# Graph attention: two of eight tile pairs gathered without the adding DMA, their edge terms added by DVE

## What was changed

Of every eight pairs, two (numbers 4 and 6) are gathered by a DMA that doesn't add. For these ACT fills nothing; PE makes their edge terms one step before they are needed, and DVE adds them to keys and values out of PSUM. `edge_order` gives the order in which PE now makes the edge terms, `place` a pair's position in it, `plains` the number of such pairs before one. Moreover DVE's other work within a step is put in another order: the two window adds stand before and after the sum by head, the rescaling of `acc` comes at the end of the step, and the block numbers are read one step earlier.

```diff
+        def plain(p):
+            return p % 8 in (4, 6)
+        def plains(p):
+            return sum(plain(i) for i in range(p))
+        def edge_order():
+            order = [p for p in range(AHEAD + 1) if not plain(p)]
+            for p in range(ET // 2):
+                order += [n for n in (p + AHEAD + 1,) if n < ET // 2 and not plain(n)]
+                order += [n for n in (p + 1,) if n < ET // 2 and plain(n)]
+            return order, {p: j for j, p in enumerate(order)}
...
 # GpSimd
-                            if t % 2 == 0:
-                                pool.wait_ge(filled, t // 2 + 1)
-                            nc.gpsimd.indirect_dma_start(out=kv[:, t % UB, :], ..., compute_op=ALU.add).then_inc(g_ready[t % UB], 16)
+                            if plain(p):
+                                if t % 2 == 0 and t >= UB:
+                                    pool.wait_ge(products, t + 2 - UB)
+                                nc.gpsimd.indirect_dma_start(out=kv[:, u, :], out_offset=None, in_=kv_tab, in_offset=row).then_inc(g_ready[u], 16)
+                            else:
+                                if t % 2 == 0:
+                                    pool.wait_ge(filled, p + 1 - plains(p))
+                                nc.gpsimd.indirect_dma_start(out=kv[:, u, :], ..., compute_op=ALU.add).then_inc(g_ready[u], 16)
...
 # DVE
+                        def add_edge_terms(p):
+                            s = 2 * p % UB
+                            e = PS[place[p] % 2][:, :].rearrange("p (v f) -> p v f", v=2)
+                            dve.wait_ge(e_ready, place[p] + 1)
+                            for v in range(2):
+                                dve.wait_ge(g_ready[s + v], gathered(2 * p + v, UB))
+                            nc.vector.tensor_tensor(kv[:, s:s + 2, 0:F], kv[:, s:s + 2, 0:F], e, ALU.add).then_inc(k_added, 1)
+                            part = u_rows[:, s:s + 2, :, 0:C3]
+                            nc.vector.tensor_tensor(part, part, e.rearrange("p v (h c) -> p v h c", h=H3), ALU.add).then_inc(v_added, 1)
+                            dve.wait_ge(k_added, plains(p) + 1)
...
 # rescale
-                            dve.wait_ge(sm.rescaled, c + 1)
...
 # add_window
+                            if t % NB == 0:
+                                dve.wait_ge(sm.rescaled, t // NB + 1)
...
 # the loop over steps of DVE
                             if p < PAIRS:
+                                if plain(p):
+                                    add_edge_terms(p)
                                 times_q(p)
                             if batch:
                                 sm.dve(dve, step, batch[0], 2 * batch[1])
+                            if 1 <= q:
+                                add_window(first, blocks[first % HB])
                             if p < PAIRS:
                                 sum_channels(p)
                             if 1 <= q:
-                                add_pair(2 * q - 2, blocks)
+                                add_window(first + 1, blocks[(first + 1) % HB])
                             if q >= 0 and q % 4 == 0 and q < PAIRS:
-                                blocks = tile_ints(2, 2 * q, HB, mybir.EngineType.DVE, NT - 1)
-                                if q % 8 == 0:
-                                    rescale(q // 8, blocks[0])
+                                blocks = following
...
+                            if q >= 0 and q % 8 == 0 and q < PAIRS:
+                                rescale(q // 8, blocks[0])
                             for g in weighed_in(p):
                                 weigh_first_heads(g)
+                            if q % 4 == 3 and 0 <= q + 1 < PAIRS:
+                                following = tile_ints(2, 2 * (q + 1), HB, mybir.EngineType.DVE, NT - 1)
...
 # ACT
-                            if p + AHEAD < PAIRS:
+                            if p + AHEAD < PAIRS and not plain(p + AHEAD):
                                 fill(p + AHEAD)
...
 # PE, edge_terms
-                            if p >= 2:
-                                pe.wait_ge(filled, p - 1)
+                            if j >= 2:
+                                last = edge_pairs[j - 2]
+                                if plain(last):
+                                    pe.wait_ge(v_added, plains(last) + 1)
+                                else:
+                                    pe.wait_ge(filled, last + 1 - plains(last))
...
 # the loop over steps of PE
-                            if p + AHEAD + 1 < PAIRS:
+                            if p + AHEAD + 1 < PAIRS and not plain(p + AHEAD + 1):
                                 edge_terms(p + AHEAD + 1)
+                            if p + 1 < PAIRS and plain(p + 1):
+                                edge_terms(p + 1)
```

More of the change, by code:

```diff
@@ L1696, in graph_layers @@
         WIN3 = 3
+        def plain(p):
[8 more added lines that the diff above has]
+            return order, {p: j for j, p in enumerate(order)}
         def attend(layer):
             tag = f"t{layer}"
-            names = "lo_in0 lo_in1 lo_in2 at_in0 at_in1 at_in2 oht_ready oh_ready e_ready filled q_ready q_used sums_done msg_ready act_ready products added zeroed dve act".split()
+            names = "lo_in0 lo_in1 lo_in2 at_in0 at_in1 at_in2 oht_ready oh_ready e_ready filled q_ready q_used sums_done msg_ready act_ready products added zeroed k_added v_added dve act".split()
             (lo_in0, lo_in1, lo_in2, at_in0, at_in1, at_in2, oht_ready, oh_ready, e_ready, filled, q_ready, q_used, sums_done, msg_ready, act_ready,
-             products, added, zeroed, dv, ac) = [sem(f"{tag}_{n}") for n in names]
+             products, added, zeroed, k_added, v_added, dv, ac) = [sem(f"{tag}_{n}") for n in names]
             lo_in, at_in = (lo_in0, lo_in1, lo_in2), (at_in0, at_in1, at_in2)
+            edge_pairs, place = edge_order()
             with ExitStack() as scope:
@@ L1716, in _ @@
                         for t in range(ET):
-                            if t % 2 == 0:
-                                pool.wait_ge(filled, t // 2 + 1)
-                            nc.gpsimd.indirect_dma_start(out=kv[:, t % UB, :], out_offset=None, in_=kv_tab,
-                                                         in_offset=bass.IndirectOffsetOnAxis(ap=srcT[:, t:t + 1], axis=0),
-                                                         compute_op=ALU.add).then_inc(g_ready[t % UB], 16)
+                            p, u = t // 2, t % UB
+                            row = bass.IndirectOffsetOnAxis(ap=srcT[:, t:t + 1], axis=0)
+                            if plain(p):
[5 more added lines that the diff above has]
+                                    pool.wait_ge(filled, p + 1 - plains(p))
+                                nc.gpsimd.indirect_dma_start(out=kv[:, u, :], out_offset=None, in_=kv_tab, in_offset=row, compute_op=ALU.add).then_inc(g_ready[u], 16)
                     @block.sync
@@ L1726, in _ @@
                             if g >= 3:
-                                sp.wait_ge(e_ready, 4 * (g - 2))
+                                sp.wait_ge(e_ready, max(place[p] for p in range(4 * (g - 3), 4 * (g - 2))) + 1)
                             sp.dma_start(aT[:, g % 3, :], attrT_tab[:, g * HB * P:(g + 1) * HB * P]).then_inc(at_in[g % 3], 16)
@@ L1771, in weigh_first_heads @@
                             dve.wait_ge(sm.w_taken, g // 2 + 1)
+                            dve.wait_ge(v_added, plains(4 * g + 4))
                             u = g * HB % UB
@@ L1794, in add_window @@
                                 dve.wait_ge(added, t)
+                            if t % NB == 0:
+                                dve.wait_ge(sm.rescaled, t // NB + 1)
                             window = acc[:, ds(block_of, 1), 0:LHW].rearrange("p a c -> p (a c)")
                             nc.vector.tensor_tensor(window, window, PS[4 + t % WIN3][:, 0:LHW], ALU.add).then_inc(added, 1)
-                        def add_pair(t, block_of):
-                            for v in range(2):
-                                add_window(t + v, block_of[(t + v) % HB])
                         nc.vector.memset(u_rows[:, :, :, C3:C3 + 1], 0.0).then_inc(zeroed, 1)
@@ L1805, in _ @@
                         places(0)
-                        blocks = None
+                        blocks = following = None
                         for p in range(STEPS):
                             q, batch = p - LAG, softmax_at(p)
+                            first = 2 * q - 2
                             if p < PAIRS:
+                                if plain(p):
+                                    add_edge_terms(p)
                                 times_q(p)
@@ L1833, in fill @@
                             u = 2 * p % UB
-                            e = PS[p % 2][:, :].rearrange("p (v f) -> p v f", v=2)
-                            act.wait_ge(e_ready, p + 1)
```

(21 more changed lines are left out.)

## The computation

```python
def _transformer_conv(x, src, dst, edge_attr, Wq, bq, Wk, bk, Wv, bv, We, be, Ws, bs):
    q = (x @ Wq + bq).reshape(n, H, C)
    k = (x @ Wk + bk).reshape(n, H, C)
    v = (x @ Wv + bv).reshape(n, H, C)
    e = (edge_attr @ We + be).reshape(-1, H, C)
    k_j = k[src] + e
    q_i = q[dst]
    alpha = jnp.einsum('ehc,ehc->eh', q_i, k_j) / jnp.sqrt(jnp.asarray(C, dtype=x.dtype))
    amax = jax.ops.segment_max(alpha, dst, num_segments=n)
    ...
    ex = jnp.exp(alpha - amax[dst])
    denom = jax.ops.segment_sum(ex, dst, num_segments=n)
    alpha = ex / (denom[dst] + EPS)
    msg = (v[src] + e) * alpha[..., None]
    out = jax.ops.segment_sum(msg, dst, num_segments=n)
    return out.reshape(n, H * C) + x @ Ws + bs
```

## Baseline

| | before |
|---|---|
| median of 3 runs | 4116.31 us (4115.9 to 4118.65) |
| the profiled execution's own time | 4109.29 us |
| its span | 4107.5 us |
| PE busy | 3112.1 us (76%) |
| DVE busy | 2777.8 us (68%) |
| GpSimd (POOL) busy | 2670.0 us (65%) |
| ACT busy | 2098.2 us (51%) |
| gathers of the fourth layer (L1719) | 880, 1377.6 us busy, 401.7 us idle before them |

### Its profile

How to read it: one execution, slowest core, us unless ns; L and a number is a source line. 1 busy time by engine, 2 the same in 40 slices (tenths; PEclk the granted TensorE clock), 3 DMA queues, 4 the chain that set the end, 5 groups by cost and what they waited for, 6 DMA issues and landing times. The chain is left out here.

```text
span 4107.5 us, 53210 instructions
## 1 busy us (share of the span) xinstructions
PE 3112.1 (76%) x11623; PEld 2111.2 (51%) x11623; DVE 2777.8 (68%) x7127; ACT 2098.2 (51%) x6077; POOL 2670.0 (65%) x2236
## 2 busy tenths in 40 slices
PE   5666673777778647878777889888869788888883
PEld 4444442444445435555434566666644566666662
DVE  4556557555554647777664888888865588888886
ACT  3454542111112423333343788787860578878885
POOL 4777772777770067777405888888830888888880
PEclk7777776999998856666688999999979899999996
DMA  4655454777773144445328999999944999999992
GB/s 142 137 128 133 131 120 134 222 240 227 228 225 96 45 135 131 132 131 133 71 93 195 196 190 195 195 193 190 191 94 148 197 197 191 195 195 192 195 177 77
DMA packets 382644, 661.08 MB, mean 161 GB/s; under 512 B 62674, under 2 KB 165059, under 8 KB 382340
## 3 DMA queue, kind: packets, MB, share of 16 engines
q0 software_dynamic: 190208, 406.78, 52.0%
q1 hardware_dynamic: 188020, 247.08, 18.8%
q10 hardware_dynamic: 4112, 3.83, 0.3%
HBM read 582.15 MB, written 75.33 MB: 160 GB/s over the span
## 5 line engine op out<-in xcount | busy, mean ns | idle before, releaser
L1719 POOL DMA_INDIRECT t_kv<-kv_tab,srcT x880 | 1377.6, 1565 | 401.7 <-issue 247.4
L1910 PE MATMUL bank<-t_kv,t_oh 128*128 128x260 f32 x1760 | 541.1, 425 | 75.4 <-ACT t_oh L1850 44.3
L1328 POOL DMA_INDIRECT grow<-h_tab,srcT x440 | 419.8, 954 | 198.5 <-issue 100.2
L484 POOL DMA_INDIRECT grow<-h_tab,srcT x440 | 420.7, 956 | 164.9 <-issue 94.1
L1882 PE MATMUL bank<-we,t_aT 128*128 128x256 f32 x1760 | 506.5, 414 | 18.0 <-DMA t_aT<-attrT_tab 17.6
L783 POOL DMA_INDIRECT grow<-x_tab,srcT x440 | 416.2, 946 | 153.5 <-issue 89.0
L1893 PE MATMUL bank<-H,t_ohT 128*128 x1760 | 497.3, 409 | 23.4 <-DVE t_ks L1750 23.3
L1869 ACT ACTIVATE t_kv<-t_kv 128x64 f32<-128x64 f32 x1760 | 461.7, 333 | 1.9 <-DVE t_kv L1766 1.9
L1796 DVE TENSOR_TENSOR acc<-acc,bank 128x260 f32 x880 | 368.7, 419 | 114.8 <-DVE acc L1796 84.9
L1910 PEld LDWEIGHTS bank<-t_kv,t_oh 128*128 128x128 f32 x1760 | 312.9, 203 | 238.5 <-ACT t_oh L1850 93.6
L1893 PEld LDWEIGHTS bank<-H,t_ohT 128*128 128x128 f32 x1760 | 360.3, 206 | 88.6 <-issue 32.1
(11 more groups left out here) (398 smaller groups left out, 4938.1 us busy)
## 6 DMA issues: line engine op xcount, KB each, us to landing
t_aT<-attrT_tab SPq DMA_DIRECT2D x110, 512.0 KB, 7.1
lob<-lo_tab SPq DMA_DIRECT2D x110, 256.0 KB
arow<-in_edge_attr SPq DMA_DIRECT2D x440, 64.0 KB
attrT_tab<-aT SPq DMA_DIRECT2D x55, 512.0 KB
t_lob<-lo_tab SPq DMA_DIRECT2D x110, 256.0 KB
grow<-h_tab,srcT POOLq DMA_INDIRECT x880, 2.8
t_kv<-kv_tab,srcT POOLq DMA_INDIRECT x880, 6.8
kv_tab<-kv SPq DMA_DIRECT2D x8, 1290.0 KB, 5.2
```

The source lines that it names most:

```text
L484: nc.gpsimd.indirect_dma_start(out=grow[:, t % RA, :], out_offset=None, in_=h_tab, in_offset=bass.IndirectOffsetOnAxis(ap=srcT[:, t:t + 1] ...
L1328: nc.gpsimd.indirect_dma_start(out=grow[:, t % R2, :], out_offset=None, in_=h2_tab, in_offset=bass.IndirectOffsetOnAxis(ap=srcT[:, t:t + 1 ...
L1719: nc.gpsimd.indirect_dma_start(out=kv[:, t % UB, :], out_offset=None, in_=kv_tab, in_offset=bass.IndirectOffsetOnAxis(ap=srcT[:, t:t + 1], ...
L1910: nc.tensor.matmul(PS[4 + t % WIN3][:, 0:LHW], oh[:, t // HB % 2, t % HB, :], kv[:, t % UB, F:KVW], start=True, stop=True).then_inc(produc ...
```

## On the chip

Change in run time: -2.5%.

The changed kernel takes 4008.43 us (median of 5 runs, 4006.48 to 4017.32), beside 4115.9 us for the kernel before, measured with it (5 runs, 4104.63 to 4118.65). The ratio is 0.9748, with a 95% interval of 0.9733 to 0.9764: 2.5% faster, about 108 us. The profiled execution has a span of 4004.7 us; DVE is busy for 2828.8 us (71%), GpSimd for 2553.8 us (64%), ACT for 1996.3 us (50%), PE for 3026.9 us (76%).

What follows compares the result with a forecast made beforehand. GpSimd's gathers were taken as the pace, DVE close behind. DVE's 2.7 us of additions, less 2.4 us from the order and 1.0 us of other waits, saved 0.7 us per group, 38 us over 55 groups: 4078 us, between 4030 and 4125.

Steps and rivals of the forecast that it cites:

- What bounded the kernel before: In the attention passes GpSimd's gathers set the pace, 30.0 us per eight pairs, with DVE close behind at 25.0 us busy.
- the relief of the DMA queues: In the attention passes, plain gathers were to give the DMA queues some relief; no size was given.
- The price of a wide plain gather: On GpSimd in the passes: near 1.0 us against 1565 ns with adding, so four free about 2.2 us per group.
- What the order gives back: DVE's waits between window adds, before rescaling and for block numbers: 2.4 us per group given back, of 2.8 us.
- the busy term: DVE's work in the passes: two additions for each of two pairs, 0.68 us each, adding 2.7 us per group.
- The waits for others: DVE's waiting for other engines, such as for queries: perhaps 1.0 us less per group as the gathers run ahead.
- Who sets the pace at the end: In the passes after the change, DVE sets the pace at about 29.3 us per group.
- The slower side: Plain gathers cost what adding ones did, DVE falls behind and holds up PE: 0.6 us more per group, 4149 us; chance 0.20.

## Looking back

### Why the prediction had the direction and not the size

**The main cause.** Two engines stood nearly level, GpSimd with its gathers in front and DVE close behind. The plain gathers relieve GpSimd but load DVE with additions, the new order relieves DVE; only both together pay. GpSimd spent 1.57 us on an adding gather and 0.30 us before it, 29.9 of the 30.0 us that eight pairs took. With the new order of DVE's work alone the kernel took 4080.2 us beside 4104.24 us, 24 us less; with the plain gathers and DVE's additions alone it took 4195.93 us, 92 us more; with both the ratio is 0.9748, about 103 us less on that base. The order is worth 24 us while all gathers add, and about 190 us (1.0217 less 0.9748, of 4104.24 us) once two pairs in eight are gathered plainly. The whole change runs at 28.3 us per eight pairs, 1.7 us less; the two passes have 55 such groups, which makes 93 of the 108 us. From their first to their last sum by head the two passes got 96 us shorter; the few microseconds beside that were not followed up.

**What bounded the kernel before: right.** The prediction had the gathers as the pace and DVE close behind. With DVE's order alone GpSimd is booked for the whole of 600 us, 503.4 us of gathers and 98.4 us before them, while DVE's wait for landing gathers grows from 5.9 to 42.6 us in such a stretch. The nearest rival was the DMA engines, whose share is 1.03: with a sixth of their bytes taken away (195 down to 161 GB/s) the kernel with the new order took 4079.93 us where it had taken 4080.2 us, with 323 gathers in 600 us as before, though a gather landed 5.8 us after its issue and no longer 7.0 us. Nor does an adding gather get shorter where GpSimd has just stood idle: with the plain gathers alone one took 1.53 us behind a wait of 4.37 us, beside a median of 1.54 us. So the relief of the DMA queues, which the prediction expected without giving it a number, brings nothing that these runs show.

**The price of a wide plain gather: right.** No row showed one, and it was put near 1.0 us from the 954 ns of the gathers of 1 KB rows. It takes 1053 ns, beside 1555 ns with adding. For four gathers that is 2.0 us per group, where the forecast had 2.2 us. The Trainium skill, "DMA: Bandwidth & Descriptors", section "SWDGE vs HWDGE vs iDMA", says that for DMAs issued from GpSimd a program on GpSimd's own cores computes the descriptors; that the gather's length on GpSimd, not the queues' load, set the time here agrees with it.

**What the order gives back: the step that failed.** The prediction gave 2.4 us per group back to DVE, taken from its waits on itself (between the window adds, before the rescaling, for block numbers), and charged the additions at 2.7 us on top of a busy time held to be fixed. The order gave back about 4 us. DVE's account per eight pairs (16 gathers), from 600 us inside the second pass (3300 to 3900 us before, 3200 to 3800 us after):

| us per eight pairs | before | after | forecast change | measured change |
|---|---|---|---|---|
| busy | 25.05 | 26.07 | +2.7 | +1.0 |
| waits on itself and for block numbers | 2.9 | 0.2 | -2.4 | -2.7 |
| waits for other engines and gathers | 1.5 | 1.6 | -1.0 | +0.1 |
| sum of these | 29.4 | 27.9 | -0.7 | -1.5 |

The eight pairs themselves take 30.0 and 28.3 us; the rest is gaps that the view of waits doesn't list. So the waits on itself were sized about right, and the busy term was wrong by 1.7 us. The order shortens busy time too, in which an overlap of two instructions counts once. Here is one step of the same work before, without softmax and one-hots, in order of time (start, duration): the product with the queries (L1750), the sum by head (L1756), the two window adds (L1796), and the next product.

```profile
3521.68 0.67 DVE L1750 TENSOR_TENSOR t_ks<-t_kv,bank 128x512 f32<-128x512 f32 x1
3522.38 0.69 DVE L1756 TENSOR_REDUCE t2s_al<-t_ks 128x8 f32<-128x512 f32 x1
3522.98 0.41 DVE L1796 TENSOR_TENSOR acc<-acc,bank 128x260 f32 x1
3523.61 0.42 DVE L1796 TENSOR_TENSOR acc<-acc,bank 128x260 f32 x1 [0.21 <-PE bank L1910]
3523.95 0.68 DVE L1750 TENSOR_TENSOR t_ks<-t_kv,bank 128x512 f32<-128x512 f32 x1
```

And after, where the product is L1783, the sum L1789 and the window adds L1831; the first lines are the two additions of a plain pair (L1771, L1773) in the step before, the last is the weighing of heads that comes next:

```profile
3508.21 0.69 DVE L1771 TENSOR_TENSOR t_kv<-t_kv,bank 128x512 f32<-128x512 f32 x1
3508.81 0.68 DVE L1773 TENSOR_TENSOR t_kv<-t_kv,bank 128x512 f32<-128x512 f32 x1
3509.41 0.68 DVE L1783 TENSOR_TENSOR t_ks<-t_kv,bank 128x512 f32<-128x512 f32 x1
...
3511.27 0.68 DVE L1783 TENSOR_TENSOR t_ks<-t_kv,bank 128x512 f32<-128x512 f32 x1
3511.87 0.42 DVE L1831 TENSOR_TENSOR acc<-acc,bank 128x260 f32 x1
3512.20 0.68 DVE L1789 TENSOR_REDUCE t2s_al<-t_ks 128x8 f32<-128x512 f32 x1
3512.80 0.41 DVE L1831 TENSOR_TENSOR acc<-acc,bank 128x260 f32 x1
3513.13 1.22 DVE L1809 TENSOR_TENSOR t_kv<-t_kv,bank 128x1024 f32<-128x1024 f32 x1
```

Read starts, not durations. Before, the sum needed the product just ahead of it and started 0.70 us after it, and the second window add needed the first and started 0.63 us after it. (In this step the view puts the 0.21 us of idle time down to PE; in 146 of 161 such waits of the stretch it is the first add.) Now other work stands between: the instruction behind the product starts 0.60 us after it, 0.08 us before the product's record ends, and the one behind the first window add 0.33 us after it. The step fell from 2.27 to 1.86 us, 0.41 us, of which only 0.21 us was shown as idle. The additions too cost 0.60 us from start to start and not 0.68: 2.4 us per group. The measured 1.0 us of busy time less these 2.4 us leaves 1.4 us per group that the order took out of busy time, beside the 2.7 us out of waits: about 4.1 us, not 2.4. Two runs that differ in the order alone show the same. Here are 22 whole groups of eight pairs of the second pass, with the plain gathers and the old order and then with the whole change (us; busy PE, PEld, DVE, ACT, POOL; granted TensorE clock, DMA share, GB/s):

```profile
3323.29:4032.81 709.52, 572.52 (x2332) 429.46 (x2332) 611.28 (x1475) 507.34 (x1541) 501.83 (x353) 0.95 0.88 181
...
3227.85:3853.36 625.51, 541.80 (x2332) 417.83 (x2332) 578.42 (x1476) 504.21 (x1541) 502.77 (x352) 0.98 0.99 205
```

DVE's busy time goes from 27.8 to 26.3 us per eight pairs, its waits on itself and for block numbers, 60.3 and 5.0 us in these stretches, from 2.7 to 0.2 us: 4.0 us together.

The Trainium skill, "VectorE: DVE Perf Modes", section "The DRAIN you can't avoid", reports that a semaphore after each of a row of DVE copies cost nothing over one at the end. Here every one of these instructions signals a semaphore in either order, and what cost 0.1 and 0.3 us each was a wait between dependent instructions; for such waits the measurement decides.

**Which half of the order it was.** With the adds kept apart but the rescaling and the block numbers left where they were, the kernel took 4043.26 us: that half is worth 41 us, 0.7 us per group. Keeping the adds apart, from 4195.93 us to 4043.26 us, is worth 153 us. It also removed the wait for block numbers ahead of the softmax scan: 12.0 us in 600 us before, 5.8 us with the plain gathers alone, none with the adds apart. That DVE's instruction stream reads the numbers earlier because it isn't held by a wait between the adds fits this, but was not tried by itself.

**The waits for others: wrong, by 1.1 us per group the other way.** The prediction expected 1.0 us per group from waits for queries and gathers, as the gathers would run ahead. The sum of DVE's waits for others went from 1.5 to 1.6 us: the waits for gathers (5.9 us in 600 us) are gone from the stretch, those for queries fell from 19.8 to 0.9 us, and waits for scatters (18.9 us, 3.7 us before) and for the edge terms of plain pairs (13.8 us) came in their place.

**Who sets the pace at the end: right.** The prediction had DVE as the pace afterwards, at 29.3 us per eight pairs; it is DVE, at 28.3 us. With the additions cut to one number per row the ratio is 0.9679 in place of 0.9748, 28 us less, and at that point GpSimd is full again at 27.7 us per group. So of the additions' 2.4 us per group only about 0.5 us is still paid for (28 us over 55 groups); behind that stands GpSimd.

**The slower side.** It was put at 4149 us, for a plain gather that costs what the adding one costs and a DVE that falls behind. The gather did become cheaper; but DVE falling behind is what the plain gathers bring without the order: 4195.93 us.

### What to carry to other kernels

Where two engines stand level, price a change for both before adding up: the half that relieves the second engine brought only 24 us alone here, and about 190 us once the other half had relieved the first engine and loaded the second. Size in-order work by the distance between starts, not by durations and idle time; putting independent work between dependent instructions shortened both here, by 0.41 us per step of about 2 us. To find whether the issuing engine or the DMA queues pace a gather, take bytes off the queues, leave the gathers as they are, and see whether the time moves.

### What was not expected of the hardware

The DMA engines' share said little here about how full they were. When the loads of edge attributes were cut, the queue of these loads went from 17.6% to 7.3% of the 16 engines' time, but that of the gathers, as many as before, rose from 85.7% to 92.2%. The total was 1.04 with 195 GB/s and 1.00 with 161 GB/s, and the time didn't move. The Trainium skill, "Perfetto Trace Analysis", section "Identifying the Most-Contended Engine", calls occupancy misleading for the 16 DMA engines; this pair of runs agrees.
